# Moving the load and store queue from SyncE to GpSimd in a streaming scale-and-add kernel

### Which function is being tuned?

```python
B, D = (16384, 2048)          # all float32
def reference(initial, X, alphas, bias):
    scale = X @ alphas        # (B, D) @ (D, 1) -> (B, 1)
    return initial * scale + X + bias
```

### Which lines change?

The block that issued the large loads and stores on SyncE is now GpSimd's. Its loop over passes is unrolled in the program. The store of the last tile is cut in three (rows 0 to 4, 4 to 6 and 6 to 8 of each partition) instead of two. Alphas are loaded as one contiguous run of 2,048 elements, where they were 16 runs of 128 with a gap of 4 between them in the buffer; the bias still is.

```diff
--- before.py
+++ after.py
@@ -29,6 +29,8 @@
     BANKS = D // BANK
     PASSES = TILES // SLOTS
     LAST = TILES - 1
+
+    LAST_PIECES = [(0, HALF_ROWS), (HALF_ROWS, HALF_ROWS + 2), (HALF_ROWS + 2, ROWS)]
     assert B % TILE_ROWS == 0 and D % BANK == 0 and D % SPRAY == 0 and TILES % SLOTS == 0
     assert 2 * BANKS <= 8 and PASSES > 2
 
@@ -50,13 +52,9 @@
 
 
         PART = D // SPRAY
-        STAGED = SPRAY * (PART + PAD)
         staging = init_tiles[0:1, SLOTS - 1].rearrange("p r d -> p (r d)")
-
-        def staged(i):
-            return staging[:, i * STAGED:(i + 1) * STAGED].rearrange("p (a d) -> p a d", a=SPRAY)[:, :, 0:PART]
-
-        alphas_row, bias_row = staged(0), staged(1)
+        alphas_row = staging[:, 0:D]
+        bias_row = staging[:, D:D + SPRAY * (PART + PAD)].rearrange("p (a d) -> p a d", a=SPRAY)[:, :, 0:PART]
 
         alphas_loaded, bias_loaded = sem("alphas_loaded"), sem("bias_loaded")
         ones_ready = sem("ones_ready")
@@ -81,28 +79,28 @@
 
         block = ctx.enter_context(nc.Block())
 
-        @block.sync
-        def _(sp):
+        @block.gpsimd
+        def _(pool):
 
 
             def load_x(n, h):
-                sp.dma_start(x_halves[:, h], tile_of(X, n)[:, half(h)]).then_inc(x_loaded[h], DMA_DONE)
+                pool.dma_start(x_halves[:, h], tile_of(X, n)[:, half(h)]).then_inc(x_loaded[h], DMA_DONE)
 
             def load_init(n, s):
-                sp.dma_start(init_tiles[:, s], tile_of(initial, n)).then_inc(init_loaded[s], DMA_DONE)
+                pool.dma_start(init_tiles[:, s], tile_of(initial, n)).then_inc(init_loaded[s], DMA_DONE)
 
             def wait_mixes(n, h):
 
-                sp.wait_ge(mixes_done, n * ROWS + (h + 1) * HALF_ROWS)
+                pool.wait_ge(mixes_done, n * ROWS + (h + 1) * HALF_ROWS)
 
             def store(n, s):
-                sp.dma_start(tile_of(out, n), init_tiles[:, s]).then_inc(stored[s], DMA_DONE)
+                pool.dma_start(tile_of(out, n), init_tiles[:, s]).then_inc(stored[s], DMA_DONE)
 
             load_x(0, 0)
             load_init(0, 0)
             load_x(0, 1)
 
-            sp.wait_ge(bias_spread, BANKS)
+            pool.wait_ge(bias_spread, BANKS)
             load_init(1, 1)
             wait_mixes(0, 0)
             load_x(1, 0)
@@ -110,32 +108,32 @@
             load_x(1, 1)
             store(0, 0)
 
-            with sp.Fori(1, PASSES) as k:
+            for k in range(1, PASSES):
                 for s in range(SLOTS):
                     n = k * SLOTS + s
                     wait_mixes(k * SLOTS + (s - 1), 0)
                     load_x(n, 0)
 
-                    sp.wait_ge(stored[s], k * DMA_DONE)
+                    pool.wait_ge(stored[s], k * DMA_DONE)
                     load_init(n, s)
                     wait_mixes(k * SLOTS + (s - 1), 1)
                     load_x(n, 1)
                     store(k * SLOTS + (s - 1), (s - 1) % SLOTS)
 
-            for h in range(HALVES):
-                wait_mixes(LAST, h)
-                sp.dma_start(tile_of(out, LAST)[:, half(h)],
-                             init_tiles[:, LAST % SLOTS, half(h)]).then_inc(last_stored, DMA_DONE)
+            for first, after in LAST_PIECES:
+                pool.wait_ge(mixes_done, LAST * ROWS + after)
+                pool.dma_start(tile_of(out, LAST)[:, first:after],
+                             init_tiles[:, LAST % SLOTS, first:after]).then_inc(last_stored, DMA_DONE)
             for s in range(SLOTS):
-                sp.wait_ge(stored[s], len(range(s, LAST, SLOTS)) * DMA_DONE)
-            sp.wait_ge(last_stored, HALVES * DMA_DONE)
+                pool.wait_ge(stored[s], len(range(s, LAST, SLOTS)) * DMA_DONE)
+            pool.wait_ge(last_stored, len(LAST_PIECES) * DMA_DONE)
 
         @block.tensor
         def _(pe):
             pe.wait_ge(ones_ready, 1)
             pe.wait_ge(alphas_loaded, DMA_DONE)
             for b in range(BANKS):
-                nc.tensor.matmul(alphas_all[:, b * BANK:(b + 1) * BANK], ones[:], bank_of_row(alphas_row, b),
+                nc.tensor.matmul(alphas_all[:, b * BANK:(b + 1) * BANK], ones[:], alphas_row[:, b * BANK:(b + 1) * BANK],
                                  start=True, stop=True).then_inc(alphas_spread, 1)
             pe.wait_ge(bias_loaded, DMA_DONE)
             for b in range(BANKS):
@@ -200,7 +198,7 @@
             def parts_of(vector):
                 return vector.rearrange("p (a d) -> p a d", a=SPRAY)
 
-            act.dma_start(alphas_row, parts_of(alphas.rearrange("d a -> a d"))).then_inc(alphas_loaded, DMA_DONE)
+            act.dma_start(alphas_row, alphas.rearrange("d a -> a d")).then_inc(alphas_loaded, DMA_DONE)
             act.dma_start(bias_row, parts_of(bias.rearrange("(a d) -> a d", a=1))).then_inc(bias_loaded, DMA_DONE)
```

### What does the profiler show before the change?

One profiled execution on the slowest core, in us unless ns is written; L12 is line 12 of the kernel. 1 busy time (PEld: TensorE's weight loads), 2 busy tenths in 40 slices (PEclk: granted clock), 3 DMA queues, 4 the chain that ended last, 5 costly groups with the idle time before them and its releaser, 6 DMA issues. The chain is left out here.

```text
span 937.3 us, 999 instructions
## 1 busy us (share of the span) xinstructions
PE 14.0 (1%) x16; PEld 5.1 (1%) x16; DVE 859.0 (92%) x513; POOL 0.2 (0%) x4
## 2 busy tenths in 40 slices
PE   5000000000000000000000000000000000000000
PEld 2000000000000000000000000000000000000000
DVE  3999999999999999999999899998999989999894
POOL 0000000000000000000000000000000000000000
DMA  9999999999999999999999999999999999999998
GB/s 403 447 403 403 442 438 413 447 442 411 440 426 431 442 447 411 436 432 443 425 447 420 428 450 439 414 433 433 431 445 442 415 436 449 425 428 442 421 435 366
DMA packets 9425, 402.68 MB, mean 430 GB/s; under 512 B 1072, under 2 KB 1104, under 8 KB 1104
## 3 DMA queue, kind: packets, MB, share of 16 engines
q1 hardware_dynamic: 9360, 402.66, 99.6%
q10 hardware_dynamic: 64, 0.02, 0.0%
HBM read 268.45 MB, written 134.22 MB: 430 GB/s over the span
## 5 line engine op out<-in xcount | busy, mean ns | idle before, releaser
L151 DVE CUSTOM_DVE_ANT_0 products<-x_halves,alphas_all 128x2048 f32<-128x2048 f32 x128 | 292.1, 2282 | 46.1 <-DMA x_halves<-in_r_X_dram 31.6
L173 DVE SCALAR_TENSOR_TENSOR init_tiles<-init_tiles,scales,x_halves 128x2048 f32<-128x2048 f32 x128 | 292.5, 2347 | 19.3 <-DMA init_tiles<-in_r_initial_dram 17.1
L157 DVE TENSOR_TENSOR x_halves<-x_halves,bias_all 128x2048 f32<-128x2048 f32 x128 | 291.9, 2283 | 0.0
L151 DVE DVE_READ_ACCUMULATOR2_ANT scales<- 128x1 f32 x128 | 10.6, 83 | 0.0
L138 PE MATMUL alphas_all<-init_tiles,ones 1*128 1x512 f32 x8 | 7.2, 1072 | 8.2 <-DMA init_tiles<-in_L_rec_alphas_dram 8.2
L142 PE MATMUL bias_all<-init_tiles,ones 1*128 1x512 f32 x8 | 7.0, 1056 | 0.0
L142 PEld LDWEIGHTS bias_all<-init_tiles,ones 1*128 1x128 f32 x8 | 2.7, 332 | 4.2 <-issue 4.2
L138 PEld LDWEIGHTS alphas_all<-init_tiles,ones 1*128 1x128 f32 x8 | 2.5, 325 | 11.3 <-issue 11.3
L177 DVE MEMSET ones<- 1x128 f32 x1 | 0.2, 165 | 0.8 <-PEq L218 0.8
L218 POOL MEMSET const-bfloat16-1.0<- 128x1 bf16 x1 | 0.1, 101 | 0.0
L218 POOL MEMSET const-uint8-127<- 128x1 uint8 x1 | 0.1, 101 | 0.0
## 6 DMA issues: line engine op xcount, KB each, us to landing
x_halves<-in_r_X_dram SPq DMA_DIRECT2D x32, 4096.0 KB, 29.4
out_dram<-init_tiles SPq DMA_DIRECT2D x2, 4096.0 KB, 20.5
init_tiles<-in_r_initial_dram SPq DMA_DIRECT2D x16, 29.0
out_dram<-init_tiles SPq DMA_DIRECT2D x15, 49.7
init_tiles<-in_L_rec_alphas_dram ACTq DMA_DIRECT2D x1, 8.0 KB, 7.3
init_tiles<-in_L_rec_bias_dram ACTq DMA_DIRECT2D x1, 8.0 KB, 9.4
```

The costliest lines, as they stand in the source:

```text
L151: nc.vector.tensor_tensor_reduce(out=products[:], in0=x_halves[:, h, r], in1=alphas_all[:], scale=1.0, scalar=0.0, op0=ALU.mult, op1=ALU.a ...
L157: nc.vector.tensor_tensor(x_halves[:, h, r], x_halves[:, h, r], bias_all[:], ALU.add).then_inc(shifts_done, 1)
L173: nc.vector.scalar_tensor_tensor(out=row, in0=row, scalar=scales[:, h, r:r + 1], in1=x_halves[:, h, r], op0=ALU.mult, op1=ALU.add).then_in ...
```

### What were the times without the change?

| | |
|---|---|
| median of three runs | 939.25 us |
| the profiled execution, own time | 939.13 us |
| its span | 937.3 us |
| VectorE busy | 859.0 us (92%) |
| moved by DMA | 402.68 MB, mean 430 GB/s |
| TensorE busy | 14.0 us |

### What was expected?

The prediction took the transfers to bound the kernel, with the DMA engines busy for 99.6% of the span. It forecast 939.25 - 2.2 = 937.0 us, the up to 0.5 us paid at the start not included, range 931.0 to 946.0 us.

### Did it help?

Run time went up by 0.75%.

The changed kernel takes 946.63 us (median of 4 runs, 945.36 to 947.03), where the kernel before takes 939.24 us in the same series. The ratio is 1.0075, with a 95% interval of 1.0063 to 1.0086: 7.4 us slower. The execution that was profiled is the fastest of the four: 945.36 us, with a span of 943.6 us against 937.3 us, so 6.2 us of the loss are in the trace to be found.

What follows compares the result with a forecast made beforehand.

Steps and rivals of the forecast that it cites:

- let the span end about 1.5 us after the last data had moved: End of kernel: 8.0 MB left at 915 us move until 933.6 us, then about 1.5 us until the last completes: 935.1 us.
- With two rows issued earlier the end comes 2.2 us sooner: End of kernel: two rows issued a pair of mixes earlier make the span 935.1 us instead of 937.3, 2.2 us less.
- The start costs up to 0.5 us: Start of kernel: nothing is ahead of the first load, so a slower issuer is paid in full, up to 0.5 us.
- Queued from GpSimd the 16 engines may be less evenly busy, 9 us: Whole span: 1% off the engines' 99.6% is some 9 us, time 946 us; chance of slower by over 0.2%: 0.29.
- More time for alphas would cost nothing: Start of kernel: a few microseconds more for alphas cost nothing, as the first 16.8 MB occupy the engines to about 39 us.
- Unrolling is hidden: Along the loop: about three transfers stand in line, so unrolling removes only issuer work that is hidden; no gain.

### Why was the prediction wrong?

The forecast was 937.0 us, 2.2 us faster; the kernel became 7.4 us slower.

**The main cause, which the prediction had no term for:** GpSimd closes its program with a DRAIN, which takes 82 ns for each transfer that it has issued, and 0.05 us besides. With 66 transfers this is 5.46 us. GpSimd must wait for the last store itself in this kernel, so the DRAIN starts after the last landing (937.9 us of 943.6 us of span) and all other engines wait for it. SyncE's DRAIN, which it replaces, takes 7 ns. With the DRAIN left out and all transfers still on GpSimd the kernel took 940.62 us instead of 946.63 us. With only the last tile's three stores and the final waits given to SyncE it took 940.76 us, as the DRAIN was then over 8 us before the end. The DRAIN was 0.13 us after 1 transfer, 2.76 us after 33, 5.37 us after 65 and 5.46 us after 66. The prediction asked what the new issuer would do at the start and along the way. It let the span end about 1.5 us after the last data had moved, whoever issued it, and put the issuer's closing at nothing: this is the step that failed. Measured from the last landing to the end of the span were 5.96 us, where the kernel before has 0.46 us.

**"With two rows issued earlier the end comes 2.2 us sooner": wrong.** The observation was right, the DMA share between 915 and 925 us was 0.87, and the pieces raised it to 0.96. But a mean share over 16 DMA engines says nothing on which of them is idle. The fast ones were, from 924.39 us on. The slowest set the end and had no gap: followed back from the packet that ends last in the kernel before (936.48 us; a packet is the piece of a transfer that one DMA engine moves at a time), each starts within 0.01 us of the end of the one ahead of it, back to 923 us and so over the issue of the last store at 925.24 us. An earlier issue has nothing to fill there. With the block back on SyncE, and the pieces, the unrolled loop and alphas in one run kept, the kernel took 939.21 us, ratio 0.9998 [0.9989, 1.0008]. The last landing was at 937.09 us, against 936.88 us before.

**"The start costs up to 0.5 us": right in kind, a little small, and left out of the number.** The forecast of 937.0 us is 939.25 - 2.2 and holds none of it. The first load is issued at 1.27 us instead of 0.74 us, and each issue takes 0.53 us and the first one 0.67 us, where SyncE's take 0.33 to 0.42 us. What GpSimd as the issuer costs without its DRAIN was measured as 1.3 us (940.62 against 939.30 us). Some 0.5 us of it is the later first issue: the first half of X has landed at 13.78 us instead of 13.22 us. The last store is also issued some 0.3 us after the last mix has ended, but that is not part of the 1.3 us: it is issued at 927.24 us in that kernel, while the slowest DMA engine lands the piece ahead of it only at 933.85 us. The rest was not located.

**"Queued from GpSimd the 16 engines may be less evenly busy, 9 us" (the rival, whose 946 us lie near the measured time): the number is near by luck, the mechanism is wrong.** In the middle nothing changed: a half of X lands after 29.2 us (29.4 us before), and with GpSimd's queue in full use but no DRAIN the DMA engines are busy for 99.5% of the span (99.6% before) and the loss is 1.3 us, not 9. The 946 us of this rival also counted on the 2.2 us won at the end, which were not there. The sixteen DMA engines do finish unevenly, but with both issuers: the first half of the last tile was reported within 2.85 us from SyncE's queue and within 2.68 us from GpSimd's. The Trainium skill ("DMA: Bandwidth & Descriptors", Latency and other measured facts) has two of the engines usually slower and guesses at GpSimd's descriptor rings as the cause. The trace agrees that some are slower and not that it takes GpSimd's queue: in the kernel before, whose large transfers all come from SyncE, three engines report over 2 us after the first one. It doesn't name the engines.

**"More time for alphas would cost nothing": borne out, though it went the other way.** Alphas in one run landed sooner: TensorE's wait for them ended at 2.6 us instead of 8.2 us, and the load behind the bias spread was issued at 16.92 us instead of 22.24 us. It bought nothing (with the block back on SyncE the kernel took 939.21 us), since the first 16.8 MB keep the queue busy to about 39 us either way, by an estimate from the mean of 430 GB/s.

**"Unrolling is hidden": borne out** by the same run on SyncE, 939.21 us with the loop unrolled. The loop, the pieces and alphas in one run were measured together only, and not one by one.

### What carries over to other kernels?

When an issuer is changed, look at what the new engine does after its last transfer, and not only at its issue times: query the line that closes the program, and take the last landing from the end of the span. If GpSimd has to issue many transfers, let another engine issue the last ones and wait for them, so that GpSimd's closing price of 82 ns per transfer passes while data still moves; here that took the kernel from 946.63 us to 940.76 us. A hole in the mean DMA share at the end is worth something only if the DMA engine that lands last has the hole; compare the times between its landings first.

### What was not expected of the hardware?

- The closing DRAIN of GpSimd: 130 ns after one transfer and 82 ns more for each further one, whatever its size. What it does for each was not looked into. When it is started with transfers in flight it ends soon after the last of its own landings (2.6 us after, with 63 transfers issued, for which the line gives 5.2 us), so a part of its work seems to be done while it waits.
- 64 loads of 16 partitions x 8 bytes, issued within 31 us, slowed the large transfers well beyond their 8 KB. These windows are of that kernel; the last number is GB/s.

```profile
50.00:100.00 50.00, 0.00 (x0) 0.00 (x0) 47.94 (x28) 30.11 (x64) 1.00 1.00 417
100.00:150.00 50.00, 0.00 (x0) 0.00 (x0) 49.70 (x32) 0.48 (x2) 1.00 0.99 356
150.00:200.00 50.00, 0.00 (x0) 0.00 (x0) 46.71 (x29) 0.00 (x0) 1.00 1.00 424
```

  The kernel before moves 426 GB/s from 100 to 150 us; 70 GB/s less for 50 us is 3.5 MB, or 8 us at 430 GB/s, and the last landing is 8.8 us later than with the last store alone on GpSimd (946.77 against 938.01 us). With 32 loads of 128 partitions the same window has 422 GB/s. Each was one execution, and the cause was not tried.
